# Query bounds of the exponentials: four matmuls of 32 output rows over blocks of 128, two steps later

**Profile.** The page is one execution under the profiler, slowest core; times in us unless marked ns, Lnnn a source line. Parts: engine busy times, 40 slices in busy tenths (PEclk is TensorE's granted clock), DMA queues, the critical chain, the costliest instruction groups (busy, mean ns, idle before and its releaser), DMA issues.

```text
span 2034.0 us, 37749 instructions; the slowest of 8 cores (2020.2 to 2034.0 us)
## 1 busy us (share of the span) xinstructions
PE 1958.1 (96%) x13100; PEld 1056.0 (52%) x13100; DVE 776.7 (38%) x1645; ACT 1090.0 (54%) x1556; POOL 156.5 (8%) x262
## 2 busy tenths in 40 slices
PE   2999999999999999999999999999999989999997
PEld 1455444444455555555555555555555545444443
DVE  3765223212223323323323332332232222677777
ACT  3865200000077777777777777777777776333332
POOL 1000000000000000000000000000000120011111
PEclk9999999999999999999999999999999999999999
DMA  7974422121122022102202202220220953443422
GB/s 238 291 259 160 97 55 57 37 60 39 37 46 50 4 50 47 34 20 47 48 6 49 47 9 45 48 42 12 48 48 6 175 190 96 107 124 115 125 90 76
DMA packets 172773, 159.39 MB, mean 78 GB/s; under 512 B 139426, under 2 KB 155810, under 8 KB 164002
## 3 DMA queue, kind: packets, MB, share of 16 engines
q1 hardware_dynamic: 163940, 119.13, 20.3%
q0 software_dynamic: 8640, 37.75, 8.5%
HBM read 136.41 MB, written 34.08 MB: 84 GB/s over the span
## 4 chain that ended last, share of the span: by engine, by line
PE 88%; DMA 3%; DVE 3%; ACT 2%; issue 2%; SPq 1%; DVEq 0%; POOL 0%; POOLq 0%; ACTq 0%
PE ps L710 29%; PE ps L697 19%; PE ps L765 13%; PE ps L745 12%; PE ps L862 6%; PE ps L846 6%; DMA xin<-x_seq 3%; PE ps L785 1%; PE tp L680 1%; ACT P L920 1%; DVE bn L1033 1%; ACT xln L883 1%; PE ps L726 1%; PE ps L732 1%; DVE kq L1069 0%
## 5 line engine op out<-in xcount | busy, mean ns | idle before, releaser
L920 ACT ACTIVATE P<-ps,negb 128x512 bf16<-128x512 f32 (+2 forms) x1344 | 851.2, 638 | 303.0 <-PE ps L745 286.9
L710 PE MATMUL ps<-xT,wqk 128*128 128x512 bf16 (+1 forms) x2816 | 797.0, 375 | 0.0
L765 PEld LDWEIGHTS ps<-v_sb,P 128*128 128x128 bf16 x4752 | 375.5, 98 | 287.6 <-issue 12.2
L765 PE MATMUL ps<-v_sb,P 128*128 128x130 bf16 x4752 | 490.0, 221 | 2.3 <-DVE P L1116 2.2
L745 PE MATMUL ps<-kq 128*128 128x512 bf16 (+2 forms) x1344 | 478.1, 356 | 10.7 <-ACT P L920 9.1
L697 PE MATMUL ps<-wv,xT 128*128 128x512 bf16 x2048 | 450.5, 381 | 0.0
L710 PEld LDWEIGHTS ps<-xT,wqk 128*128 128x128 bf16 x2816 | 275.0, 98 | 163.6 <-issue 1.9
L697 PEld LDWEIGHTS ps<-wv,xT 128*128 128x128 bf16 x2048 | 199.7, 98 | 236.8 <-issue 4.6
L1069 DVE TENSOR_SCALAR kq<-ps,bqk 128x512 bf16<-128x512 f32 (+1 forms) x176 | 129.8, 738 | 415.5 <-PE ps L710 415.2
L1054 DVE TENSOR_TENSOR vst<-ps,bvb 128x512 bf16<-128x512 f32 x128 | 88.4, 690 | 285.1 <-PE ps L697 285.1
L920 ACT ACT_TABLE_LOAD x1 | 1.3, 1283 | 333.4 <-DMA v_g<-vst 333.4
(11 more groups left out here) (82 smaller groups left out, 916.9 us busy)
## 6 DMA issues: line engine op xcount, KB each, us to landing
xin<-x_seq SPq DMA_DIRECT2D x32, 1024.0 KB, 7.5
v_g<-vst SPq DMA_DIRECT2D x128, 128.0 KB, 1.7
v_sb<-v_g SPq DMA_DIRECT2D x16, 1024.0 KB, 12.3
x<-x_seq SPq DMA_DIRECT2D x11, 1024.0 KB, 5.1
out<-x SPq DMA_DIRECT2D x10, 1024.0 KB, 3.8
stage<-wv_p SPq DMA_DIRECT2D x8, 1024.0 KB, 11.5
wqk<-wq_p POOLq DMA_DIRECT2D x16, 512.0 KB, 7.5
wqk<-wk_p POOLq DMA_DIRECT2D x16, 512.0 KB, 9.9
```

The costliest lines, as they stand in the source:

```text
L710: mm = pe.matmul(ps[:, JOB + job % 2, 0:n * 128], wqk[p][:, 0 if kind == "q" else 1, kc, :], xt_cols(pl, a, n, kc), start=(kc == 0), stop= ...
L765: mm = pe.matmul(ps[:, Y_BANK + u % YB, (t - t0) * VW:(t - t0 + 1) * VW], P[:, s % RP, t * 128:(t + 1) * 128], v_sb[h % 2][:, kt, :], star ...
L920: a.activation(P[:, s % RP, q0 * 128:m], ps[:, S_BANK + s % 2, q0 * 128:m], AF.Exp, bias=negb[:, k:k + 1], scale=SCALE).then_inc(S["exp_ok ...
```

**Timings so far.**

| what | before |
|---|---|
| time, median of 3 runs | 2039.09 us (2036.85 to 2040.33) |
| profiled execution: time, span of slowest core | 2035.6 us, 2034.0 us |
| spans of even cores 0, 2, 4, 6 | 2020.2, 2022.9, 2031.8, 2028.2 us |
| spans of odd cores 1, 3, 5, 7 | 2034.0, 2033.1, 2030.5, 2032.9 us |
| slowest core (1): TensorE, ScalarE, VectorE busy | 96%, 54%, 38% |
| TensorE in the chain that ended last | 88% |
| query sums (L726), core 1 and core 4 | 48 and 96 |
| TensorE idle ahead of them, core 1 | 9.6 us (issue) and 3.7 us (squares on VectorE) |
| the same, core 4 | 0.5 and 0.2 us |
| maximum over a query sum (L1085), median of one | 681 ns |
| VectorE's chain after the second key sum of a head, core 1 | 768.50 to 771.02 us |

**Computes.**

```python
q = einsum('btc,hcd->bhtd', x, Wq) + bq;  k, v alike      # x is layer-normed
scores = einsum('bhtd,bhsd->bhts', q, k) * scale
probs = softmax(scores + causal, axis=-1)
y = einsum('bhts,bhsd->bhtd', probs, v)
x = x + layernorm(y @ Wo + bo)
x = x + layernorm(per_token_int8(layernorm(x)) @ weight.T * scales + bias)
```

**Modification.** A query sum becomes four matmuls of 32 output rows, each over 128 queries (the last block is repeated in chunks of 384). VectorE then takes a maximum over 128 columns in place of 384 or 512, and folds the four groups of 32 partitions with four copies, a maximum and four copies, as it does for the keys. All sums, of queries and keys, are due five steps after their projection in place of three.

```diff
-            at = self.done[j] + 3
+            at = self.done[j] + 5
...
-                w.wait_ge("misc_rd", pl.misc[("bound", h, pl.job_of[("q", c)])] + 1)
+                w.wait_ge("qm_ok", 4 * n + 4)
...
                 if kind == "q":
-                    m = 128 * pl.queries[i][1]
-                    mm = pe.matmul(ps[:, MISC, 0:m], ones[:, :], sqq[:, 0:m],
-                                   start=True, stop=True)
+                    for q in range(4):
+                        r = 128 * min(q, pl.queries[i][1] - 1)
+                        mm = pe.matmul(ps[32 * q:32 * q + 32, MISC, 0:128], ones[:, 0:32],
+                                       sqq[:, r:r + 128], start=True, stop=True)
...
                 if kind == "q":
-                    m = 128 * pl.queries[i][1]
                     n = h * NC + pl.bound_order.index(i)
+                    v.tensor_reduce(qr[:, :], ps[:, MISC, 0:128], AX.X, ALU.max
+                                    ).then_inc(S["misc_rd"], 1)
+                    w.wait_ge("misc_rd", use + 1)
+                    for q in range(4):
+                        last = v.tensor_copy(qq4[0:32, q:q + 1], qr[32 * q:32 * q + 32, :])
+                    last.then_inc(S["qr_ok"], 1)
+                    w.wait_ge("qr_ok", 2 * n + 1)
+                    v.tensor_reduce(qq4[32:64, 0:1], qq4[0:32, :], AX.X, ALU.max
+                                    ).then_inc(S["qr_ok"], 1)
+                    w.wait_ge("qr_ok", 2 * n + 2)
                     if n >= NC:
                         w.wait_ge("bt_ok", n - NC + 1)
-                    v.tensor_reduce(qm[:, i:i + 1], ps[:, MISC, 0:m], AX.X, ALU.max
-                                    ).then_inc(S["misc_rd"], 1)
+                    for q in range(4):
+                        v.tensor_copy(qm[32 * q:32 * q + 32, i:i + 1], qq4[32:64, 0:1]
+                                      ).then_inc(S["qm_ok"], 1)
                     return
```

More of the change, by code:

```diff
@@ L212 @@
         + ["job_mm", "job_ev"] + ["vs%d" % i for i in range(4)] + ["vl0", "vl1"]
-        + ["sq_ok", "misc_mm", "misc_rd", "kr_ok", "km_ok", "bt_ok", "pw_ok", "negb_ok"]
+        + ["sq_ok", "misc_mm", "misc_rd", "kr_ok", "km_ok", "qr_ok", "qm_ok", "bt_ok", "pw_ok", "negb_ok"]
         + ["s_mm", "exp_ok", "mask_ok", "one_ok", "pv_mm", "rec_ok", "y_ev"]
@@ L288, in build_nc @@
         kr = at("kr", [128, 2], F32, small + 1920)
+        qr = at("qr", [128, 1], F32, small + 1408)
+        qq4 = at("qq4", [128, 4], F32, small + 1440)
         kq4 = at("kq4", [128, 4], F32, small + 1952)
```

**Effect.** Slower: a run takes 1.6% more time than it did.

| what | before | after |
|---|---|---|
| time, median of 5 runs | 2039.09 us (2035.34 to 2040.82) | 2066.86 us (2065.18 to 2224.89) |
| ratio after to before | | 1.0163 (95%: 1.0133 to 1.0192) |
| span, even cores 4 and 6 | 2031.8, 2028.2 us | 2061.7, 2064.6 us |
| span, odd cores 5 and 7 | 2030.5, 2032.9 us | 2033.5, 2033.7 us |

The change is slower by 28 us at the medians, 1.4%; the ratio also counts the profiled execution, of 2085.26 us. It is the even cores that lose.

A forecast was written before the change was run, and what follows sets the result against it. TensorE, busy 96% of the span, was taken to set the pace. Even cores: 7 us of slots plus 1 to 3 us of delayed masks; odd cores about +4; slowest 4 to 9 us more: 2045.5 us (2038 to 2056).

The forecast's parts named there:

- the sums' slots: TensorE's attention loop: a new query sum takes an estimated 0.26 us, against 0.21 for 512 columns and 0.16 for 384.
- the squares' wait: Odd cores, before one query sum per head: 13.3 us in all that may come back; about 2 us expected.
- "1 to 3 us": VectorE on even cores: its chain after a sum grows towards the key sums' 2.5 us, which can delay masks.
- the 7 forecast: TensorE on even cores: 48 sums of each width cost 2.4 + 4.8 = 7 us more in slots.
- "TensorE would stand for the mask instead": Odd cores' change of heads: without the sum, value matmuls wait for VectorE's mask; only about 0.1 us per head back.
- "Both kinds of cores stand near 2032 to 2034": Spans before the change: even and odd cores taken as about equal, so the slowest gains 4 to 9 us.

**Why the prediction was right in its direction and wrong in its size.**

The forecast was slower, by about 6 us, from 2039.1 to 2045.5 us (2038 to 2056); measured were 28 us, 2066.86.

- **The main cause was not in the sum: the key sums move too.** The forecast priced the sums' slots on TensorE and took the two later steps as free apart from the squares' wait. The bound that an exponential subtracts needs the key maximum of its head, and on even cores that maximum now came 2.7 us later against the next head's first scores: the first bound started 1.81 us ahead of them in place of 4.55. Two steps are most of that; the rest is that VectorE now evicts and squares a query projection first, so that its maximum starts at 715.32 us on a sum that was done at 714.63. GpSimd makes six bounds in a row from there, some 1.45 us each, and the fifth is needed three steps into the head. There was no slack: ScalarE's wait for it grew from 0.29 to 3.39 us and TensorE stood 1.68 us for ScalarE. With only the key sums moved, the kernel before took 2060.4 to 2065.2 us; with only the key sums put back, the changed kernel took 2051.4.
- **"1 to 3 us" for VectorE's longer chain on even cores was the wrong size.** With the key sums early, the changed kernel took 2051.4 us with the fold, which joins the four groups of 32 partitions, and 2032.1 without it: 19 us. VectorE makes the fold of a head's last sum but one among the masks of the head's last four steps, and TensorE stood 0.62 us for a mask there, and 0.83 us for squares where all the new sums were issued at the old step (2063.1 to 2065.5 us). The two causes do not add: with late keys, leaving out the fold gave back nothing (2076.0 to 2084.4 us). TensorE then stood up to 2.3 us at once for ScalarE in place of 0.60 for the mask and 1.68 for ScalarE, and some heads took 68.5 us, the others 66.8 as with the fold.
- **The slot was right.** Estimated were 0.26 us for four matmuls over 128 columns, measured 0.27, against 0.21 for one over 512. With early keys and no fold a head of an even core took 64.6 us for 64.4, about 4 us in all for the 7 forecast, and the kernel was no slower than before (2032.05 us, ratio 0.9990). Part of the difference is that TensorE's waits for ScalarE fell from 2.6 to 0.3 us in nine heads. The Trainium skill, "TensorEngine Tiling (Array Packing)", Key Properties, says that a change of the tiling mode drains TensorE. The trace fits this but does not show a drain: 128 columns should be a quarter of the 0.21 us that 512 take (an estimate), and the rest of the 0.27 goes around them.
- **On odd cores the step "TensorE would stand for the mask instead" failed.** It took two masks at 780.43 us for those that the next value matmuls need; they belong to later steps. In the changed kernel those matmuls started at 780.58 us on core 5, before the squares were done at 780.73. The forecast had 0.1 us per head back and 0.21 lost again for the slot; with the later step alone a head of an odd core went from 72.38 to 71.97 us, so 0.4 came back with the slot paid. With the new sums as well it took mostly 72.2 to 72.4. The spans of odd cores 5 and 7 rose by 3.0 and 0.8 us, to 2033.5 and 2033.7, but they no longer set the end.
- **"Both kinds of cores stand near 2032 to 2034" held for one even core of four.** In the profiled execution of the kernel before, even cores took 2020.2, 2022.9, 2028.2 and 2031.8 us, odd ones 2030.5 to 2034.0. A loss of 8 to 10 us on even cores, as forecast, would have put only two of them behind the odd ones. By estimate, 2.4 us in each of 16 heads is 38 us, of which 28 show at the slowest core.

So the main cause of the 28 us is the due step of the key sums, which starts the bounds of the next head too late on even cores; behind it, and partly in its shadow, stands the fold on VectorE.

**What to carry to other kernels.**

When one number sets the issue step of several producers, follow each of them to its first consumer, across the engines and into the next loop turn, and read the slack there: here a wait of 0.29 us already showed that there was none. Work on an engine that is busy half of the time (VectorE of core 4, 101 of 200 us in the changed kernel's loop) can still cost TensorE when it stands in program order ahead of something that TensorE is about to need. Where two waits end at the same place, undoing one of them alone can give back little or nothing, so experiments go in pairs.

**What the runs showed that was not expected.**

In the kernel before with all sums, still in their old form, two steps later, a stop of TensorE of 2.1 us at the change of heads was followed in some heads by a granted clock of 0.56 over 3 us, and such heads took 68.1 to 68.5 us in place of 66.5 with the same waits. The Trainium skill, "TensorE: Matmul & The Clock Gate", Part 1, has two levels for this clock, 1.2 GHz when idle and 2.4 GHz when busy. The trace agrees in that the granted clock was 1.00 before the stop, 0.56 behind it and 1.00 again 6 us later. Heads of the changed kernel, with stops of 0.60 and 1.68 us, kept to 66.8 to 67.0 us.
